# Attention with a residual norm on one core: the order of TensorE's five stages, and the PSUM banks they write

### Which function is being tuned?

```python
q = _heads(seq_inputs @ Wq + bq)
k = _heads(seq_inputs @ Wk + bk)
v = _heads(seq_inputs @ Wv + bv)
scores = jnp.einsum('bhqd,bhkd->bhqk', q, k) / np.sqrt(HEAD_SIZE)
bias = jnp.where(graph_mask, 0.0, NEG)[:, None]
probs = jax.nn.softmax(scores + bias, axis=-1)
ctx = jnp.einsum('bhqk,bhkd->bhqd', probs, v)
ctx = ctx.transpose(0, 2, 1, 3).reshape(B, S, H)
x = _layernorm(x + ctx @ Wf + bf, axis=-1)
```

### What does the change do?

In a slot TensorE makes the scores, then v of the next batch, then the last product, then q and k, then the contexts. The last product goes to the two banks of the contexts (in the last three batches it goes to score banks, as before); v goes to the banks of the first two heads just masked; q and k go to those of heads 4, 5 and 2. A batch of odd number takes the score banks in the order 4, 5, 2, 3, 0, 1, so that q and k of each chunk lie in banks that its own first scores take. ScalarE, VectorE and GpSimd have their work of a slot put in another order to go with it. In the first slot the second half of v comes after q and k. No matmul is added or taken away.

```diff
+QK_HEAD = (4, 5, 2)
-        def y_bank(n, j):
-            late = isinstance(n, int) and n >= B - 3
-            return bank_s[(2 * (n == B - 1), 2 * (n == B - 1) + 1)[j] if late else (5, 0)[j]]
+        def score_bank(h, par):
+            return bank_s[h if par == 0 else 4 - h + 2 * (h % 2)]
+        def qk_bank(c, par):
+            return score_bank(QK_HEAD[c], 1 - par)
+        def v_place(n, j, par):
+            return bank_c[:, j * 512:j * 512 + H] if isinstance(n, int) and n == 0 else score_bank(j, 1 - par)[:, 0:H]
+        def y_place(n, j):
+            if isinstance(n, int) and n >= B - 3:
+                return score_bank(2 * (n == B - 1) + j, (B - 1) % 2)[:, 0:H]
+            return bank_c[:, j * 512:j * 512 + H]
...
 # TensorE: project_qk, project_v
-                wait(pe, masked[c], n)
+                wait(pe, masked[QK_HEAD[c]], n)
...
-                wait(pe, masked[3 + j], n)
+                wait(pe, masked[j], n)
+                if j == 0 and gates is None:
+                    wait(pe, x_lo_done, n + 1)
...
 # TensorE: scores(s, c, par)
                 wait(pe, qk_done[c], s + 1)
-                if c == 0:
-                    wait(pe, qk_out_done[1], s + 1)
-                    wait(pe, y_done[1], s - 2)
-                v_here = not isinstance(s, int) or s > 0
-                if c == 1:
-                    wait(pe, qk_out_done[2], s + 1)
-                    if v_here:
-                        wait(pe, v_done[0], s + 1)
-                if c == 2:
-                    if v_here:
-                        wait(pe, v_done[1], s + 1)
-                    wait(pe, y_done[0], s - 2)
+                if c < 2:
+                    wait(pe, qk_out_done[c + 1], s + 1)
+                elif not isinstance(s, int) or s > 0:
+                    for j in range(J):
+                        wait(pe, v_done[j], s + 1)
...
 # TensorE: context
-                    wait(pe, ctx_lo_done[0], n)
+                    wait(pe, y_done[0], n)
                 if c == 2:
-                    wait(pe, ctx_lo_done[1], n)
+                    wait(pe, y_done[1], n)
...
 # TensorE: out_product; its waits for ctx_lo_done[0] and [1] stay
-                    wait(pe, masked[5], n + 3)
-                else:
-                    wait(pe, qk_out_done[0], n + 4)
...
 # TensorE: slot
                     for c in range(C):
-                        scores(s, c)
+                        scores(s, c, par)
+                first = isinstance(s, int) and s == 0
                 if has(s + 1):
-                    for c in range(C):
-                        project_qk(s + 1, c, 1 - par)
-                    for j in range(J):
-                        project_v(s + 1, j, 1 - par)
+                    project_v(s + 1, 0, 1 - par)
+                    if not first:
+                        project_v(s + 1, 1, 1 - par)
                 if has(s - 2):
                     ...
                         out_product(s - 2, j)
+                if has(s + 1):
+                    for c in range(C):
+                        project_qk(s + 1, c, 1 - par)
+                    if first:
+                        project_v(s + 1, 1, 1 - par)
                 if has(s - 1):
                     for c in range(C):
                         context(s - 1, c, 1 - par)
...
 # ScalarE: x_high, slot
-                wait(act, v_mm[J - 1], n - 1)
+                if isinstance(n, int) and n <= 3:
+                    wait(act, v_mm[J - 1], n - 1)
+                else:
+                    wait(act, qk_mm[C - 1], n - 1)
...
-                more = has(s + 1)
+                if has(s - 2):
+                    ctx_high(s - 2, 0)
+                    ctx_high(s - 2, 1)
+                if has(s):
+                    for h in range(3):
+                        exps(s, h)
                 if has(s + 2):
                     x_high(s + 2, par)
                 if has(s):
-                    for h in range(3):
+                    for h in range(3, HEADS):
                         exps(s, h)
-                if has(s - 2):
-                    ctx_high(s - 2, 0)
-                if more:
-                    qk_out(s + 1, 0)
-                    qk_high(s + 1, 0)
-                if has(s):
-                    exps(s, 3)
-                if has(s - 2):
-                    ctx_high(s - 2, 1)
-                if has(s):
-                    exps(s, 4)
-                    exps(s, 5)
-                if more:
-                    for c in range(1, C):
-                        qk_out(s + 1, c)
+                if has(s + 1):
+                    for c in range(C):
+                        qk_out(s + 1, c, 1 - par)
                         qk_high(s + 1, c)
                     for j in range(J):
                         copy_v(s + 1, j, 1 - par)
...
 # VectorE: slot, as it reads after the change
+                if isinstance(s, int) and s == 0:
+                    dve.wait_ge(mask_done, 1)
                 if has(s):
                     mask_scores(after, 0, par)
                     mask_scores(after, 1, par)
                     mask_scores(after, 2, par)
                     invert(s, 0)
                 if has(s - 2):
                     ctx_low(s - 2, 0)
                 if has(s):
                     mask_scores(after, 3, par)
                     invert(s, 1)
                 if has(s - 2):
                     ctx_low(s - 2, 1)
                 if has(s):
                     mask_scores(after, 4, par)
                     invert(s, 2)
                     mask_scores(after, 5, par)
                     turn_blocks(s, 0, par)
                     invert(s, 3)
                     turn_blocks(s, 1, par)
                     invert(s, 4)
                 if has(s - 2):
                     add_resid(s - 2, 0, par)
                     layer_norm(s - 2, 0, par)
                 if has(s):
                     turn_blocks(s, 2, par)
                     invert(s, 5)
                     turn_blocks(s, 3, par)
                 if has(s - 2):
                     add_resid(s - 2, 1, par)
                     layer_norm(s - 2, 1, par)
                 if has(s):
                     turn_blocks(s, 4, par)
                     turn_blocks(s, 5, par)
                 if has(s + 1):
                     make_mask(s + 1, old)
                     wait(dve, mask_done, s + 2)
                 if has(s - 2):
                     for j in range(J):
                         normalise(s - 2, j, par)
...
 # GpSimd: slot
                 if has(s):
-                    for h in range(3):
+                    for h in range(HEADS):
                         divide(s, h)
                 first = isinstance(s, int) and s == 0
-                if has(s + 1) and not first:
-                    qk_low(s + 1, 0)
-                if has(s):
-                    for h in range(3, HEADS):
-                        divide(s, h)
+                if has(s + 2) and not first:
+                    x_low(s + 2, par)
+                if has(s - 2):
+                    for j in range(J):
+                        inv_std(s - 2, j)
                 if has(s + 1):
-                    if first:
-                        qk_low(s + 1, 0)
-                    qk_low(s + 1, 1)
-                    qk_low(s + 1, 2)
-                if has(s + 2):
+                    for c in range(C):
+                        qk_low(s + 1, c)
+                if first:
                     x_low(s + 2, par)
                 if isinstance(s, int) and s == 1:
                     f_w_low()
-                if has(s - 2):
-                    for j in range(J):
-                        inv_std(s - 2, j)
```

More of the change, by code:

```diff
@@ L137, in wait @@
                 engine.wait_ge(semaphore, batches)
-        def y_bank(n, j):
-            late = isinstance(n, int) and n >= B - 3
-            return bank_s[(2 * (n == B - 1), 2 * (n == B - 1) + 1)[j] if late else (5, 0)[j]]
+        def score_bank(h, par):
[8 more added lines that the diff above has]
+            return bank_c[:, j * 512:j * 512 + H]
         def late_bank(c):
-            return bank_s[4][:, c * T:(c + 1) * T] if c < 2 else bank_s[5][:, 0:T]
+            there = score_bank(4 + c // 2, (B - 1) % 2)
+            return there[:, (c % 2) * T:(c % 2 + 1) * T]
         def dmas(n, par):
@@ L276, in project @@
                 half = "qk".index(kind) * T
-                return product3(bank_s[c][:, half:half + T],
+                return product3(qk_bank(c, par)[:, half:half + T],
                                 lambda i: (w_hi[kind][:, i, cols], xT_hi[par][:, i, :]),
@@ L290, in project_v @@
             def project_v(n, j, par, gates=None):
-                wait(pe, masked[3 + j], n)
+                wait(pe, masked[j], n)
+                if j == 0 and gates is None:
+                    wait(pe, x_lo_done, n + 1)
                 rows = slice(j * P, (j + 1) * P)
-                to = bank_c[:, j * 512:j * 512 + H] if isinstance(n, int) and n == 0 else bank_s[3 + j][:, 0:H]
```

(120 more changed lines are left out.)

1 line of the change is left out of this document (removed).

### Where does the old version spend its time?

How to read it: one execution, slowest core, us unless ns; L and a number is a source line. 1 busy time by engine, 2 the same in 40 slices (tenths; PEclk the granted TensorE clock), 3 DMA queues, 4 the chain that set the end, 5 groups by cost and what they waited for, 6 DMA issues and landing times.

```text
span 592.8 us, 15244 instructions
## 1 busy us (share of the span) xinstructions
PE 584.1 (99%) x4843; PEld 534.9 (90%) x4843; DVE 460.6 (78%) x1607; ACT 416.6 (70%) x1261; POOL 470.3 (79%) x419
## 2 busy tenths in 40 slices
PE   9999999999999999999999999999999999999995
PEld 8989988899888999888999888999888998889974
DVE  5668887788877787877788877788777878777887
ACT  6887866668766678766678666687666787666780
POOL 0889877887778888778987778977788887789773
PEclk9999999999999999999999999999999999999998
DMA  8246456666566565555565566665655655555662
GB/s 263 68 133 166 116 152 158 170 170 151 146 160 158 158 180 139 151 157 157 157 177 143 148 157 158 168 152 144 162 157 157 177 142 147 147 163 140 164 184 80
DMA packets 69975, 91.56 MB, mean 154 GB/s; under 512 B 10304, under 2 KB 65856, under 8 KB 69952
## 3 DMA queue, kind: packets, MB, share of 16 engines
q1 hardware_dynamic: 69952, 91.27, 58.5%
HBM read 29.89 MB, written 12.58 MB: 72 GB/s over the span
## 4 chain that ended last, share of the span: by engine, by line
PE 97%; DVE 2%; DMA 1%; issue 0%; POOL 0%; POOLq 0%; SPq 0%
PE bank_s L270 68%; PE bank_c L337 14%; PE bank_s L321 13%; PE bank_c L270 1%; DMA xT_raw<-xT_dram 1%; PE bank_s L416 0%; PE bank_c L423 0%; PE bank_s L423 0%; DVE stats L658 0%; DVE y L653 0%; DVE probs L622 0%; POOL rstd L810 0%; DVE xT_lo L675 0%; DVE ctx_lo L634 0%; POOLq L37 0%
## 5 line engine op out<-in xcount | busy, mean ns | idle before, releaser
L804 POOL TENSOR_TENSOR probs<-probs,inv 128x512 f32<-128x512 f32 x192 | 196.0, 1042 | 88.0 <-DVE inv L629 87.9
L477 ACT ACTIVATE probs<-probs,least 128x256 f32<-128x256 f32 x384 | 190.5, 499 | 6.7 <-DVE least L622 6.5
L622 DVE CUSTOM_DVE_ANT_0 probs<-bank_s,mask 128x256 f32<-128x256 f32 x384 | 140.8, 417 | 46.6 <-PE bank_s L321 46.6
L642 DVE STREAM_TRANSPOSE blocks<-probs 128x512 f32<-128x512 f32 x186 | 129.7, 702 | 28.3 <-POOL probs L804 28.3
L516 ACT COPY v<-bank_s 128x384 f32<-128x384 f32 x62 | 26.8, 483 | 147.1 <-PE bank_c L337 146.3
L816 POOL TENSOR_TENSOR qk_lo<-qk,qk_hi 128x512 fp32r<-128x512 f32 x93 | 124.6, 1353 | 0.3 <-ACT qk_hi L500 0.2
L337 PE MATMUL bank_c<-probsT,v 128*64 128x256 f32 x720 | 84.3, 383 | 0.0
L270 PE MATMUL bank_s<-xT_hi,wq_hi 128*128 128x256 f32 x288 | 83.5, 291 | 0.0
L270 PE MATMUL bank_s<-xT_hi,wk_hi 128*128 128x256 f32 x288 | 80.7, 280 | 0.0
L270 PE MATMUL bank_s<-xT_lo,wq_hi 128*128 128x256 f32 x288 | 80.1, 279 | 0.3 <-DVE xT_lo L675 0.3
L270 PE MATMUL bank_s<-xT_hi,wk_lo 128*128 128x256 f32 x288 | 80.4, 279 | 0.0
(11 more groups left out here) (76 smaller groups left out, 1455.9 us busy)
## 6 DMA issues: line engine op xcount, KB each, us to landing
probsT<-blocks SPq DMA_DIRECT2D x480, 96.0 KB, 2.1
xT_raw<-xT_dram SPq DMA_DIRECT2D x32, 384.0 KB, 3.2
resid<-x_dram SPq DMA_DIRECT2D x32, 384.0 KB, 4.7
out_dram<-y SPq DMA_DIRECT2D x31, 384.0 KB, 5.1
adj_in<-adj_dram SPq DMA_DIRECT2D x32, 64.0 KB, 2.8
blocks<-blocks SPq DMA_DIRECT2D x16, 96.0 KB, 2.2
wq_raw<-wq_dram SPq DMA_DIRECT2D x3, 192.0 KB, 4.2
wk_raw<-wk_dram SPq DMA_DIRECT2D x3, 192.0 KB, 4.1
```

The costliest lines, as they stand in the source:

```text
L477: e = act.activation(probs[:, h, j, :], probs[:, h, j, :], ACT.Exp, bias=least[:, h, j:j + 1], scale=-1.0, accum_out=total[:, h, j:j + 1])
L622: m = dve.tensor_tensor_reduce(probs[:, h, j, :], bank_s[h][:, j * T:(j + 1) * T], mask[par][:, j, :], -SCALE, LEAST_START, ALU.add, ALU.m ...
L642: t = dve.transpose(blocks[par][:, :, :, h].rearrange("p k r j b -> p j (k r) b"), probs[:, h].rearrange("p j (m a) -> p j m a", a=BLOCK))
L804: pool.tensor_tensor(probs[:, h], probs[:, h], inv[:, h, :].unsqueeze(2).to_broadcast((P, J, T)), ALU.mult).then_inc(probs_done[h], 1)
```

### How long did it take before?

| what | before |
|---|---|
| time, median of 3 | 595.14 us |
| the profiled execution's own time, and its span | 594.85 us, 592.8 us |
| TensorE busy | 584.1 us (99%) |
| VectorE busy | 460.6 us (78%) |
| GpSimd busy | 470.3 us (79%) |
| ScalarE busy | 416.6 us (70%) |
| granted TensorE clock, mean | 0.997 of full speed |
| share of TensorE in the chain that ended last | 97% |

### What did the forecast say?

The prediction took TensorE as the bound, busy 584.1 of 592.8 us, with no steady gain. It summed 595.1 + 1.0 (start stall) + 0.1 = 596.2 us, range 594.8 to 599.5.

### What happened to the run time?

Run time stayed within half a per cent, down by 0.39%.

The kernel after takes 592.73 us, the median of 6 runs (592.54 to 593.53), beside 595.17 us before: a ratio of 0.9961 with a 95% interval of 0.9952 to 0.9971. It is faster by 2.4 us, or 0.4%. The profiled execution has a span of 590.4 us (before 592.8).

A forecast was written before the change was run, and what follows sets the result against it.

The forecast's parts named there:

- The steady part can only lose: TensorE's repeated slots: same matmuls, five stages and five switches, so they stay equal or lose through a late wait.
- the strongest way to the other side: Last product and v a hundredth quicker in new places: 594.1 us or less; faster by over 0.2% had chance 0.10.
- The last product's tight wait: Last product, 5.55 us into the slot, needs contexts' low parts; VectorE's 5.4 us of work leaves 0.15 us, no loss.
- The other waits: Waits for v's copies, q's and k's low parts and the residual's addition: half a microsecond or more of room.
- A stall of about 1.0 us at the start: TensorE waits once for GpSimd's low part of x for batch 2, ready at 31.75 us, needed about 30.8.
- The end keeps its chain: After the steady slots, the kernel's closing chain of work was expected to stay as before.

### Why was the prediction wrong?

The kernel took 592.73 us where 596.2 was forecast with a range from 594.8. The forecast said that it would at best keep its time, and it became faster by 2.4 us. The main cause is that a slot of TensorE's work takes 17.873 us and not 17.987, which is -3.29 us over 29 slots. Two things make it up. v's matmuls follow one another every 0.1731 us and no longer every 0.1767 (0.064 us a slot, 1.9 us in all). The scores no longer wait for a copy of v (0.048 us a slot, 1.4 us in all).

- **"The steady part can only lose."** This is the step that failed: it put the change of a slot at nothing or a loss, and a slot became 0.113 us shorter. It rested on TensorE being busy in all of a slot and on no stage waiting for another. Busy time could not show either loss. Matmuls are recorded 0.28 or 0.34 us long and start 0.12 or 0.18 us apart, so they overlap, and a wait of 0.05 us between two of them leaves the engine busy. The stretch that the forecast read had scores of 2.35 us; 17 of the 29 slots have 2.41 or more. The starts show it: in such a slot one pair of scores comes 0.17 us behind the one ahead, where all the others come after 0.12, and these are just the slots in which the first copy of v ends 0.65 us into the slot and not 0.60.
- **The scores' wait.** With this wait moved to the third of the scores' three chunks, v and half of the last product in other banks for it, and the order of before kept, the kernel took 593.78 us beside 595.09 (ratio 0.9982, 0.9970 to 0.9993). Its scores took 2.348 us, so 1.2 us of the 1.4 over the 29 slots is shown without the new order; the other 0.2 us (2.348 to 2.340 us) came only with it.
- **v's pitch.** The forecast named quicker matmuls as the strongest way to the other side, with a hundredth less on v and the last product, and put the time at 594.1 us. Quicker matmuls did come: 2.0% on v and nothing on the last product. The reason that it gave, what the engines beside TensorE do at that moment, is shown by no run, and their busy time speaks against it as the whole reason. v is slow beside 2.60 us of VectorE, 3.17 of ScalarE and 3.20 of GpSimd in a window of 3.20 us before. It is quick beside 3.22, 3.22 and 1.64 in one of 3.22 us after, and quick beside 0.48, 0.48 and 3.04 in one of 3.10 us with v moved behind the contexts.
- **What v's pitch goes with.** In the steady slots (from the third on) it goes with v's place. With v behind q and k it is 0.1767 us; with the last product between them (595.88 us) or a small matmul of 64 rows straight ahead of v (607.27 us) it stays 0.1767. In the new order, behind contexts and scores, it is 0.1731. Behind the contexts at the end of the slot (631.75 us) it is 0.1733 in 29 slots, but there TensorE had also waited about 1.05 us ahead of the last product; in the one slot with contexts and without that wait it is 0.1746. Half of v put back behind q and k (635.87 us) went at 0.1744 to 0.1746, between the two. In the second slot of the new order, with no contexts yet ahead of it, v goes at 0.1731 behind a wait of 0.91 us and at 0.1766 once that wait is removed. So among steady slots without a wait, v was quick only in those with the contexts between q and k and v; in the second slot a wait was enough in their place. What in the engine makes it so is open. The granted clock is 0.997 in both profiled runs, so it is not the clock.
- **The last product's tight wait: 0.15 us of room, no loss.** No loss came, and the room was larger. The contexts' low parts end at 67.14 us, 5.23 us into a slot that starts at 61.91, and the last product starts at 67.48, so the room is 0.34 us. With half of v taken from ahead of it, it stood waiting in every slot and the kernel took 635.87 us.
- **The other waits have half a microsecond or more.** They cost nothing: no steady wait of TensorE is in the trace after, and its scores take 2.34 us in all 29 slots. How much room each has was not measured.
- **A stall of about 1.0 us at the start.** This held: 0.91 us, for the low part of x. The start as a whole cost 0.76 us. With that low part made two steps earlier, the stall went and the kernel took 592.08 us, 0.65 us less than the change alone.
- **The end keeps its chain.** It did, and costs 0.11 us more.

The sum as it should have stood: 595.17 - 3.29 + 0.76 + 0.11 = 592.75 us, with 1.9 of the 3.29 from v and 1.4 from the scores. The measured time is 592.73.

### What carries over to other kernels?

Where an engine is busy for 99% of the span, compare the starts of its instructions with each other, slot by slot and stage by stage: a wait shorter than an instruction's recorded length, and a pitch that differs for the same work in another place, did not appear in its busy time or in its list of waits here. A wait for a buffer belongs as late as the buffer's place allows; choosing another bank for v moved one by 0.7 us, a chunk of the scores, and that kernel gained 1.3 us where the whole reordering gained 2.4. When one stage is moved, write down for all stages behind it how much earlier they now stand. Three kernels lost to a wait that this would have shown: the last product put behind the first chunk of q and k (610.07 us), half of v put back behind q and k (635.87), and v put behind the contexts (631.75).

### What did the runs show of the hardware?

The same 128x128 by 384-column matmuls of v start 0.1733 us apart in one place and 0.1767 in another, 2% more. Before and after the change, each kernel keeps to one of them in all its slots but the first two. Seen in ns, the quick pitch repeats 173, 173, 174 and the slow one 176, 177, 176, 178, 175. A stage in the slow pitch holds it over all its 18 matmuls; the last product behind q and k starts slowly (185, 176, 182 ns) and then falls to the quick one. There is a third pitch between: 0.1746 us with half of v put back behind q and k.

Place alone does not fix the pitch. In the opening of four kernels whose TensorE does the same work in the same order, the second half of v of batch 0 went at 0.1729 us (before), 0.1747 (the scores' wait moved), 0.1749 (v behind the last product) and 0.1766 (v behind the contexts).

q and k have more than one pitch too, and theirs is worth more. Their 54 matmuls of 256 columns start 0.1178 us apart in every steady slot of every kernel here. In slot 1 of two kernels, behind a wait of 0.30 us (the scores' wait moved) and of 0.21 us (v behind the contexts) for the low part of x, all of the stage went at 0.1133, 4% less. Over a stage that is 0.24 us, more than twice what the whole change gained in a slot. No run tried to hold it, and two slots do not show that the wait is its cause.

The Trainium skill, "TensorE: Matmul & The Clock Gate", section "Back-to-back issue gap", gives columns / 2.4 GHz + 2.5 ns for matmuls taken alone, and says that in a stream of weight loads and matmuls both set the spacing. By that formula 384 columns would be an estimate of 162.5 ns. This case's traces show 173.3 and 176.7 ns with a weight load for each matmul, so the measurement decides here; that the weight loads make the difference is not shown by any run.

A matmul of 64 rows by 64 columns between matmuls of 128 rows cost 0.42 us in each slot: 0.22 us until the next matmul started, and 0.09 and 0.10 us more in the steps on either side of it.
